# Attention a with half-height diagonal masks, paired score products and P V in batches of two key tiles

### Which function is being tuned?

```python
def _L0_attn_a_ref(x, Wqkv, Wo):          # D = 256, H = 16, HD = 16, x is (1, 1024, 256)
    qkv = (x @ Wqkv).reshape(B, S, 3, H, HD)
    ...
    scores = jnp.einsum('bhqd,bhkd->bhqk', q, k) * HD ** (-0.5)
    causal = jnp.tril(jnp.ones((S, S), dtype=bool))
    scores = jnp.where(causal, scores, jnp.float32(-1000000000.0))
    a = jax.nn.softmax(scores, axis=-1)
    o = jnp.einsum('bhqk,bhkd->bhqd', a, v)
    o = o.transpose(0, 2, 1, 3).reshape(B, S, H * HD)
    return o @ Wo
x = x + _L0_attn_a_ref(_layernorm(x, axis=-1), Wqkv, Wo)
x = x + ffn(_layernorm(x));  x = x + attn_b(_layernorm(x));  x = x + ffn(_layernorm(x))
```

### What does the change do?

It does four things. The diagonal mask product, 128 rows high, is split in two of 64 rows for each head, on the same half of TensorE's rows as the head's scores; the second part covers only the last 64 columns. `mask2` holds identity and mask for both parts, in both halves of the partitions. The exponentials' scores are issued for two heads at once, one in each half of the rows, into two single banks of the ring of three. P V is issued for two key tiles at a time, each over all its columns, where a tile had been split into stretches of 256; `pT` has six slots and not five. The model in `ordered()` has new constants, among them 0.15 us for a change between 64 and 128 rows (`halves`), and so gives another order.

```diff
-            c.step(dve.tensor_copy(k.mask_bf[:, :], k.mask[:, :]))
+            c.step(dve.tensor_copy(k.mask_bf[:, :], k.mask[:, 0:P]))
+            c.step(dve.tensor_copy(k.mask2[:, :, :].rearrange("p a b -> p (a b)"), k.mask[:, P:5 * P]))
...
-    SLOTS = 5
-    MAX_HEADS, MAX_BANKS = 2, (0, 2)
-    EXP_HEADS, EXP_BANKS = 1, (4, 5, 6)
+    SLOTS = 6
+    MAX_BANKS = (0, 2)
+    EXP_BANKS = (4, 5, 6)
...
-        self.values = []
-        for i, (_, kt, q0) in enumerate(self.tiles):
-            step = BANK // 2 if kt else BANK
-            self.values += [(i, a, min(a + step, BANK)) for a in range(q0, BANK, step)]
...
+            if v < len(self.tiles) // 2 and 4 * v + 4 <= e:
+                ready = exp_done[4 * v + 3] + (0.8 if self.diagonal[2 * v + 1] else 0.0)
...
+                options.append((max(pe, ready) + (0.0 if max(ready, pe) + 0.8 < min(dve, act) else 0.6), 0, 0.0, "value"))
...
             def maximum(i):
...
                 if diagonal:
-                    for j in range(w.MAX_HEADS):
-                        ins = pe.matmul(out[:, j, n - P:n], k.ident_bf[:, :], k.mask_bf[:, :], start=False, stop=True)
+                    for part in range(2):
+                        for j in range(2):
+                            r = slice(64 * j, 64 * j + 64)
+                            ins = pe.matmul(out[:, j, n - P + 64 * part:n], k.mask2[r, part, 0:P], k.mask2[r, part, P + 64 * part:2 * P],
+                                            start=False, stop=part == 1)
...
             def exponent(i):
-                u, kt, h, q0 = w.exps[i]
+                u, kt, p, q0 = w.exps[i]
...
+                exp_slot("exp", 2 * i)
+                exp_slot("exp", 2 * i + 1)
+                for j in range(2):
+                    r = slice(64 * j, 64 * j + 64)
+                    pe.matmul(exp_bank("exp", 2 * i + j)[:, 0:BANK - q0], k.kT[r, 2 * g + p, kt * P:(kt + 1) * P],
+                              k.qT[r, 2 * g + p, half * BANK + q0:(half + 1) * BANK], start=True, stop=True).then_inc(s("exp_scores"), 1)

             def value(n):
+                pe.wait_ge(s("exp"), 8 * n + 8)
+                if w.diagonal[2 * n + 1]:
+                    pe.wait_ge(s("masked"), sum(w.diagonal[:2 * n + 2]))
+                for i in (2 * n, 2 * n + 1):
+                    u, kt, q0 = w.tiles[i]
+                    half, g = w.UNITS[u]
                     if kt == 0 and u >= 1:
                         pe.wait_ge(s("o_out"), u)
-                for j in range(4):
-                    ins = pe.matmul(summed()[32 * j:32 * j + 32, a:b], k.v_a[:, kt, 4 * g + j, :],
-                                    k.pT[:, i % w.SLOTS, j, a - q0:b - q0], start=(kt == 0), stop=(i + 1 == w.tile_end[u]))
-                if b == BANK:
+                    for j in range(4):
+                        ins = pe.matmul(summed()[32 * j:32 * j + 32, q0:BANK], k.v_a[:, kt, 4 * g + j, :],
+                                        k.pT[:, i % w.SLOTS, j, 0:BANK - q0], start=(kt == 0), stop=(i + 1 == w.tile_end[u]))
                     ins.then_inc(s("pv"), 1)
...
-        k.mask = sb("mask", [P, P], F32, w)
+        k.mask = sb("mask", [P, 5 * P], F32, w)
+        k.mask2 = sb("mask2", [P, 2, 2 * P], BF16)
```

More of the change, by code:

```diff
@@ L509, in __init__ @@
                 for c in range(half + 1):
-                    for h in range(0, 4, self.MAX_HEADS):
-                        self.maxes.append((u, qt, c, h, min(BANK, (qt + 1) * P - c * BANK)))
+                    for p in range(2):
+                        self.maxes.append((u, qt, c, p, min(BANK, (qt + 1) * P - c * BANK)))
             self.max_end.append(len(self.maxes))
@@ L516, in __init__ @@
                 self.tiles.append((u, kt, q0))
-                for h in range(0, 4, self.EXP_HEADS):
-                    self.exps.append((u, kt, h, q0))
+                for p in range(2):
+                    self.exps.append((u, kt, p, q0))
             self.tile_end.append(len(self.tiles))
-        self.values = []
-        for i, (_, kt, q0) in enumerate(self.tiles):
-            step = BANK // 2 if kt else BANK
-            self.values += [(i, a, min(a + step, BANK)) for a in range(q0, BANK, step)]
-        self.value_end = [n for n in range(len(self.values)) if self.values[n][2] == BANK]
-        self.per_tile = 4 // self.EXP_HEADS
         self.diagonal = [kt >= 4 * self.UNITS[u][0] for u, kt, _ in self.tiles]
         self.order = self.ordered()
-        self.exp_ring = [x for x in self.order if x[0] in ("turn", "exp")]
+        self.exp_ring = []
+        for kind, i in self.order:
+            if kind == "turn":
+                self.exp_ring.append((kind, i))
+            elif kind == "exp":
+                self.exp_ring += [(kind, 2 * i), (kind, 2 * i + 1)]
     def ordered(self):
@@ L534, in ordered @@
         pe = dve = act = 0.0
-        max_free, exp_free = [0.0] * len(self.MAX_BANKS), [0.0] * len(self.EXP_BANKS)
+        halves = True
+        max_free, ring = [0.0] * len(self.MAX_BANKS), [0.0] * len(self.EXP_BANKS)
         m_ready, m_in, exp_done, v_done, out_done = [], [], [], [], []
-        handoff = 0.2
-        while m < len(self.maxes) or e < len(self.exps) or v < len(self.values):
+        while m < len(self.maxes) or e < len(self.exps) or v < len(self.tiles) // 2:
             options = []
@@ L540, in ordered @@
             if m < len(self.maxes) and self.maxes[m][0] <= t + 1:
[L541 to L544, removed]
+                options.append((max(pe, max_free[m % 2]), 1, dve, "max"))
+            if t < len(m_ready) and (t < 2 or 2 * v >= self.tile_end[t - 2]):
+                options.append((max(pe, m_ready[t], ring[-3]), 0, 0.0, "turn"))
@@ L545, in ordered @@
             if e < len(self.exps) and self.exps[e][0] < t:
[L546 to L554, removed]
-                    ready = max(ready, out_done[u - 1])
-                options.append((max(pe, ready), 0, 0.0, "value"))
@@ L557, in ordered @@
[L557 to L560, removed]
-            if kind == "max":
[L562 to L565, removed]
+                u, old = self.exps[e][0], (e // 2 - self.SLOTS) // 2
@@ new lines, in ordered @@
+                if e // 2 < self.SLOTS or old < v:
+                    held = v_done[old] if e // 2 >= self.SLOTS else 0.0
+                    options.append((max(pe, m_in[u], ring[-2], held - 0.4), 1, act, "exp"))
+            if v < len(self.tiles) // 2 and 4 * v + 4 <= e:
+                ready = exp_done[4 * v + 3] + (0.8 if self.diagonal[2 * v + 1] else 0.0)
+                u, kt, _ = self.tiles[2 * v]
+                if kt == 0 and u:
+                    ready = max(ready, out_done[u - 1])
+                options.append((max(pe, ready) + (0.0 if max(ready, pe) + 0.8 < min(dve, act) else 0.6), 0, 0.0, "value"))
@@ L566, in ordered @@
+            begin, _, _, kind = min(options)
+            if kind == "max":
+                u, qt, c, _, n = self.maxes[m]
+                pe = begin + 0.15 * (not halves) + 0.09 + n / 2400 + 0.15 * (c == qt // 4)
+                halves = True
+                dve = max(dve, pe + 0.25) + 0.17 + n * 2 / 960
+                max_free[m % 2] = dve + 0.1
                 out.append(("max", m))
@@ L569, in ordered @@
                     dve += 0.6
-                    m_ready.append(dve + handoff)
+                    m_ready.append(dve + 0.1)
             elif kind == "turn":
[L572 to L575, removed]
+                pe = begin + 0.15 * halves + 0.35
+                halves = False
+                act = max(act, pe + 0.25) + 0.6
+                ring.append(act + 0.1)
+                m_in.append(act + 2.8)
                 out.append(("turn", t))
@@ L578, in ordered @@
             elif kind == "exp":
[L579 to L583, removed]
+                n = BANK - self.exps[e][3]
+                pe = begin + 0.15 * (not halves) + 0.09 + n / 2400
+                halves = True
+                for _ in range(2):
+                    act = max(act, pe + 0.2) + 0.18 + n / 1200
+                    ring.append(act + 0.1)
+                exp_done.append(act + 0.1)
                 out.append(("exp", e))
@@ L586, in ordered @@
             else:
-                pe = begin + 0.05 + (b - a) / 600
-                v_done.append(pe + handoff)
+                begin = max(pe, ready)
+                pe = begin + 0.15 * halves + sum(0.1 + (BANK - self.tiles[2 * v + n][2]) / 600 for n in range(2))
+                halves = False
+                v_done.append(pe + 0.2)
                 out.append(("value", v))
                 v += 1
-                if b == BANK and tile + 1 in self.tile_end:
-                    act = max(act, pe + handoff) + 0.6
-                    out_done.append(act + handoff)
+                if 2 * v in self.tile_end:
+                    act = max(act, pe + 0.2) + 0.6
+                    out_done.append(act + 0.1)
         return out
@@ L601, in max_banks, with exp_bank @@
     def max_banks(i):
```

(57 more changed lines are left out.)

### Where does the old version spend its time?

The page is one execution under the profiler, slowest core; times in us unless marked ns, Lnnn a source line. Parts: engine busy times, 40 slices in busy tenths (PEclk is TensorE's granted clock), DMA queues, the critical chain, the costliest instruction groups (busy, mean ns, idle before and its releaser), DMA issues. The chain is left out here.

```text
span 820.2 us, 13630 instructions
## 1 busy us (share of the span) xinstructions
PE 731.3 (89%) x5124; PEld 507.7 (62%) x5124; DVE 484.3 (59%) x929; ACT 431.9 (53%) x910; POOL 136.0 (17%) x114
## 2 busy tenths in 40 slices
PE   4978998999868879997999999999999999676886
PEld 2764444444356767663677777777777777466675
DVE  5666387773087673426455555565555555775766
ACT  2542364677626853254465555555656556331684
POOL 4000120111113300000222121313130400241300
PEclk9986597998897986987899999999999999779798
DMA  7000000000019101001101010101010100000001
GB/s 240 1 1 2 1 3 2 2 3 2 1 38 271 44 9 61 13 2 26 26 1 28 1 27 2 27 1 26 2 27 2 26 2 2 1 1 0 1 1 52
DMA packets 11872, 20.00 MB, mean 24 GB/s; under 512 B 2432, under 2 KB 8832, under 8 KB 11488
## 3 DMA queue, kind: packets, MB, share of 16 engines
q1 hardware_dynamic: 11392, 18.28, 8.2%
q10 hardware_dynamic: 416, 0.85, 0.3%
HBM read 13.49 MB, written 1.05 MB: 18 GB/s over the span
## 5 line engine op out<-in xcount | busy, mean ns | idle before, releaser
L396 PE MATMUL banks<-k_hl,q_hl 128*128 128x512 f32 (+3 forms) x576 | 139.3, 369 | 7.1 <-DVE q_hl L1581 4.2
L445 DVE TENSOR_REDUCE nmax<-banks 128x1 f32<-128x256 f32 (+7 forms) x128 | 96.4, 753 | 83.0 <-PE banks L398 82.4
L471 ACT ACTIVATE prob_b<-banks,nmax 128x256 f32<-128x256 f32 (+7 forms) x128 | 94.9, 742 | 68.2 <-DVE nmax L445 66.4
L396 PEld LDWEIGHTS banks<-k_hl,q_hl 128*128 128x128 f32 x576 | 95.0, 192 | 35.1 <-issue 16.9
L695 DVE TENSOR_REDUCE nmp<-banks 128x2 f32<-128x1024 f32 (+3 forms) x96 | 88.8, 954 | 41.2 <-PE banks L638 34.4
L721 ACT ACTIVATE pT_a<-banks 128x512 f32<-128x512 f32 (+3 forms) x192 | 83.4, 492 | 52.8 <-PE banks L658 52.0
L463 ACT ACTIVATE pT_b<-banks 128x512 f32<-128x512 f32 (+2 forms) x96 | 52.0, 542 | 71.7 <-PE banks L407 71.4
L407 PE MATMUL banks<-ident,prob_b 128*128 128x128 f32 x576 | 86.1, 276 | 0.3 <-ACT pT_b L463 0.3
L1589 POOL TENSOR_TENSOR swp<-swp,sin 64x1024 f32<-64x1024 f32 x14 | 33.2, 2374 | 284.8 <-DMA swp<-xn 284.8
L420 PE MATMUL banks<-pT_b,c_tok 128*64 128x128 f32 x1152 | 77.3, 279 | 0.6 <-DVE oT_b L453 0.5
L420 PEld LDWEIGHTS banks<-pT_b,c_tok 128*64 128x64 f32 x1152 | 61.7, 137 | 11.3 <-issue 10.3
(11 more groups left out here) (255 smaller groups left out, 1222.0 us busy)
## 6 DMA issues: line engine op xcount, KB each, us to landing
swp<-xn SPq DMA_DIRECT2D x28, 128.0 KB, 2.3
w_ob<-in_L_attn_b_W_o SPq DMA_DIRECT2D x1, 2048.0 KB, 19.0
x<-in_L_attn_a_x SPq DMA_DIRECT2D x2, 512.0 KB, 6.3
w_fc<-in_L_ffn_w_fc SPq DMA_DIRECT2D x1, 1024.0 KB, 10.3
w_pr<-in_L_ffn_w_proj SPq DMA_DIRECT2D x1, 1024.0 KB, 12.8
w_qc<-in_L_attn_b_W_qc SPq DMA_DIRECT2D x1, 1024.0 KB, 8.8
w_idx<-in_L_attn_b_W_idx SPq DMA_DIRECT2D x1, 1024.0 KB, 4.9
out<-x SPq DMA_DIRECT2D x8, 128.0 KB, 1.8
```

Of the source, the lines that this page charges most:

```text
L396: ins = pe.matmul(out, q, kk[:, c0:c0 + n], start=(m == 0), stop=(m == len(ps) - 1 and not last))
L445: dve.tensor_reduce(k.nmax[:, qt_of[i], units[u][0] * hu + j:units[u][0] * hu + j + 1], scores_of(i), AX.X, ALU.max, negate=True).then_inc ...
L471: act.activation(probs_of(i, 0, nk), scores_of(i), ACT.Exp, bias=k.nmax[:, qt_of[i], h:h + 1], accum_out=k.den[:, qt_of[i], h:h + 1]).then ...
```

### How long did it take before?

| what | value |
| --- | --- |
| time, median of 3 | 818.17 us (816.19 to 830.96) |
| profiled execution, own time | 821.88 us |
| profiled execution, span | 820.2 us |
| granted TensorE clock, mean | 0.903 of full speed |
| TensorE busy | 731.3 us, 89% of the span |
| VectorE busy | 484.3 us, 59% |
| ScalarE busy | 431.9 us, 53% |
| GpSimd busy | 136.0 us, 17% |

### What was expected?

The prediction took TensorE to bound attention a. Savings of 14 + 9 + 10 = 33 us of its time, a little over half counted as 18 us, gave 818 - 18 = 800 us, range 785 to 814 us.

### Did it help?

Change in run time: +2.3%.

The changed kernel took 835.0 us (median of 4, 831.92 to 836.4) against 817.18 us before (median of 4). The ratio is 1.0229 with a 95% interval of 1.0184 to 1.0273: slower by 2.3%, though the interval leaves open whether it is by more than 2%. The profiled execution took 836.4 us with a span of 834.7 us. Some executions of a kernel are over 1.5% longer than its fastest, at a lower granted clock: the ratios here leave them out, the medians and ranges do not.

The account below looks back on a forecast made before the run.

Parts of the forecast that it names:

- three savings counted on: In attention a, TensorE's time was to fall by 14 us (masks), 9 us (batches) and 10 us (pairs), 33 us in sum.
- TensorE bounds the stage, so what it saves is mostly on the path: Attention a: VectorE and ScalarE wait for TensorE, so its savings mostly shorten the path until one of them becomes the limit.
- Half-height masks, 14 us: Mask products in attention a: staying at their scores' 64 rows removes nearly all of the 14.1 us of weight-load pauses.
- Batches of two tiles, 9 us: P V in attention a: 24 groups out of 72 remove about half of 10.1 + 8.1 us of pauses, 9 us.
- three kinds of pauses counted before: TensorE's weight loads: 14.1 us before mask products, 10.1 us before exponential scores, 8.1 us before P V products.
- Pairs, 10 us: Exponentials' scores: 192 products took 65.9 us singly, 52.2 us in pairs of row halves; 10 of these 13.7 us counted.
- less queued ahead: Attention a: a pair takes two of three banks, leaving ScalarE less queued; a reason not all 33 us becomes time.
- comes after eight exponentials: P V: a batch of two tiles comes after eight exponentials; another reason not all 33 us becomes time.
- The strongest way to the other side: Pairs and batches starve ScalarE, clock falls for 20 us more: about 835 us; slower by over 2% had chance 0.05.

### Why was the prediction wrong?

The forecast was 800 us, faster, and the kernel took 835.0 us against 817.18 us. The main cause: a pair of exponentials' scores waited for both of its banks before its first product, beside P V in batches of two tiles. That left ScalarE dry between pairs and, for up to 2.88 us, at a batch. With nothing changed but that wait, the second bank's moved behind the first product, the kernel took 815.59 us, 19.4 us less; by the ratios to the kernel before (1.0229 and 1.001) it is about 18 us, and attention a ended 18.4 us earlier. That is the whole slowdown. That no gain was left besides has its own reasons: of the three savings counted on, only the one of the masks came.

**TensorE bounds the stage, so what it saves is mostly on the path: this step failed.** TensorE was busy 152.9 of 159.7 us in attention a before, and 142.0 of 174.4 us after. The work saved became waiting, because TensorE and ScalarE hand three banks to and fro, and the change took two of them at a time. A full busy row told what TensorE did, not that it could go on without ScalarE's answer. TensorE's products for the exponentials had almost never waited for ScalarE (1.4 us), and only their weights' loads had (25.4 us), mostly beside running products; after the change the products waited 22.1 us and the loads 32.3 us. Neither ScalarE nor VectorE had become the limit: they were busy for 92.7 and 91.0 us of the 174.4.

**Half-height masks, 14 us: right.** With this part alone the kernel before takes 802.87 us against 815.58 us on the same chip, 12.7 us less. The trace shows the loads of the mask's weights pausing 14.1 us before it and 2.4 us with it (6.3 us in the changed kernel). The Trainium skill, "TensorE: Matmul & The Clock Gate", section "Step-by-step: what each phase is for", says that TensorE pulls loads of weights ahead of running products when their row groups don't conflict, or when they go to the background weight buffer; the fall of these pauses agrees.

**Batches of two tiles, 9 us: this step failed.** With half-height masks, batches and six slots, but single exponentials, the kernel took 803.04 us, and with the masks alone 802.87 us: nothing gained (attention a ended at 211.3 and 207.2 us in their profiles). Loads of P V's weights paused 8.1 us (24 times) before and 16.0 us (43 times) there, though the batches were a third as many as the stretches of before. Nor is a pause of the loads a sure measure of time to be won: the three kinds of pauses counted before, 32.3 us, stood beside products that were idle for only 6.8 us of the stage. I had counted changes of height only; but within a batch the loads of weights pause again, with no change of height. With single exponentials two groups of four loads in the middle of a batch paused 0.30 us each at full clock. In the changed kernel's row of loads (L675 is P V, L723 the exponentials) they pause 0.45 and 0.64 us while the clock falls:

```profile
215.12 0.16 PEld L675 LDWEIGHTS banks<-pT_a,v_a 128*32 128x32 f32 x8 [0.25 <-ACT pT_a L723]
215.73 0.22 PEld L675 LDWEIGHTS banks<-pT_a,v_a 128*32 128x32 f32 x4 [0.45 <-issue]
216.58 0.22 PEld L675 LDWEIGHTS banks<-pT_a,v_a 128*32 128x32 f32 x4 [0.64 <-issue]
```

**Pairs, 10 us: this step failed, and by its sign.** The products of the exponentials' scores did save 16.6 us of busy time (65.9 to 49.3 us). Yet with half-height masks, pairs and P V by single tiles the kernel took 814.28 us, where the masks alone took 802.87 us: 11.4 us lost in the medians, 8.5 us by the ratios (0.9975 and 0.9871). In its last unit TensorE waited 0.77 us ahead of a pair, and ScalarE 0.16 us for it. All ten of its runs (806.38 us and more) were slower than all four of the other's (805.15 us and less), so the sign is sure; the size isn't, for in the profiles attention a ended only 2.6 us later, and the order of the products differs too.

**The two together are worse than their sum.** Over masks alone, batches cost 0, pairs 8.5 us and both 29 us by the ratios (0, 11.4 and 32 us in the medians). In the changed kernel ScalarE has about 1.1 us of exponentials ahead when a batch begins. One tile holds TensorE for 1.07 us at full clock, and ScalarE loses 0.38 us; two tiles of 512 columns hold it for 1.92 us, or for 3.41 us where the clock was mostly at its lower level, and ScalarE loses up to 2.88 us. The prediction had both facts, "less queued ahead" and "comes after eight exponentials", and used them only to halve a gain.

**The strongest way to the other side was the one that came, and its time is luck in part.** It said: pairs and batches starve ScalarE, the clock falls for 20 us more, 835 us. The starving came, and the clock. But its price was some 10 us beyond what the saved pauses return, and 818 + 10 is 828 and not 835 us. The granted clock was 0.83 of full over 159.7 us before and 0.77 over 174.4 us after. Of its two levels, 1.2 and 2.4 GHz, the lower one held for about 54 us before, 80 us after (26 more) and, with the second bank's wait moved, 56 us (estimates: twice the missing share of each stretch, 0.82 over 156.0 us in the last). Ahead of a fall near 202 us (0.94 in the two microseconds before it, 0.50 in the two behind it), TensorE had issued only pairs (L662) since 198.6 us and waited 0.64 to 0.77 us for ScalarE between them:

```profile
198.59 0.51 PE L662 MATMUL banks<-qT,kT 64*128 64x512 f32 x2
199.87 0.44 PE L662 MATMUL banks<-qT,kT 64*128 64x384 f32 x2 [0.77 <-ACT pT_a L723]
200.95 0.44 PE L662 MATMUL banks<-qT,kT 64*128 64x384 f32 x2 [0.64 <-ACT pT_a L723]
202.03 0.58 PE L662 MATMUL banks<-qT,kT 64*128 64x256 f32 x2 [0.64 <-ACT pT_a L723]
203.14 0.58 PE L662 MATMUL banks<-qT,kT 64*128 64x256 f32 x2 [0.53 <-ACT pT_a L723]
```

When the waits of the tail, from the start of the last maximum to the last copy, were filled with further products of whole columns, the clock from 188 to 224 us stood at 1.00 where it had been 0.74, and the tail took 43.6 us and not 48.8; with as many products of 32 columns the clock stood at 0.67 and the tail took 51.8 us. So the clock is a part, some 5 us of the tail or more, and not the whole: at 0.93 over its whole length the tail was still 12.9 us longer than before the change, at 0.83. In that the filling has a share that wasn't separated. With the second bank's wait moved and nothing filled in, it took 37.4 us at 0.86. Over the whole stage the clock may have taken more: with P V by single tiles, where the exponentials' scores waited for ScalarE as long as in the changed kernel (54.1 and 54.4 us), it was 0.90 over 147.3 us, an estimated 29 us at the lower level against 80. The Trainium skill, "TensorE: Matmul & The Clock Gate", section "A second HAM failure mode: psum-queue depth-cycling", tells of a kernel whose TensorE idles briefly between groups while it cycles PSUM banks and whose clock swings between two levels. This case's trace agrees: over stretches of two microseconds in the tail the clock stood at 0.50 from 202 us, at 1.00 from 212 us and at 0.50 again from 216 us. The chance of 0.05 for this outcome was the misjudgement.

What stays open: the order of the products is laid down by a model, and comes out anew where pairs or batches are undone; only the moved wait, the filling products and the masks alone were run in an unchanged order. So 18 to 19 us for the wait is the firm number, and the 21 to 32 us for undoing batches or pairs hold the new order too. Even with the wait moved, pairs and batches took 815.59 us where single exponentials and batches took 803.04 us; whether these 12.6 us are the pairs or the order was not shown. The six slots were never run alone.

### What carries over to other kernels?

Where two engines hand a small ring of buffers to and fro, count what the faster one has queued at the moment the other begins its longest block; a pair that waits for both its buffers shortens that queue. Let each product wait for its own bank, directly ahead of it; here that gave back what the pairs and batches had cost, though not what was hoped for from them. And before a saving on a fully busy engine is booked, look at whether the change adds a wait for its consumer in the same loop.

### What did the runs show of the hardware?

A busier TensorE had the lower clock here. From 182 to 202 us the kernel with pairs and P V by single tiles had TensorE busy for 13.67 us at a clock of 1.00:

```profile
182.00:202.00 20.00, 13.67 (x96) 4.56 (x96) 0.00 (x0) 15.30 (x34) 2.54 (x4) 1.00 0.01 1
```

The changed kernel had it busy for 14.92 us in that stretch, at 0.84:

```profile
182.00:202.00 20.00, 14.92 (x102) 5.00 (x91) 5.24 (x7) 12.29 (x24) 0.63 (x1) 0.84 0.00 1
```

The stages behind attention a are the same in all of these kernels, and yet took 589.8 us (masks alone) to 598.0 us (before) in the profiles. The mean clock over them was 0.93 and 0.92 (about 590 us of each). Before and after had 598.0 and 597.8 us, so their difference is clean; but a comparison of other kernels here has up to 8 us from stages that no edit touched, and the time at which attention a ended is the better measure. It isn't free of this either: the kernel with 32-column filling is the changed kernel up to the last maximum, and yet reached it 5.0 us earlier (183.1 against 188.1 us).
